# Lambda block: nine of sixteen output tiles over ScalarE and GpSimd, four T buffers, one PSUM buffer for both content products

**Profile.** One profiled execution on the slowest core, in us unless ns is written; L12 is line 12 of the kernel. 1 busy time (PEld: TensorE's weight loads), 2 busy tenths in 40 slices (PEclk: granted clock), 3 DMA queues, 4 the chain that ended last, 5 costly groups with the idle time before them and its releaser, 6 DMA issues.

```text
span 5062.8 us, 120727 instructions
## 1 busy us (share of the span) xinstructions
PE 4606.1 (91%) x49366; PEld 2722.9 (54%) x49366; DVE 3032.9 (60%) x4759; ACT 2228.5 (44%) x2752; POOL 744.0 (15%) x433
## 2 busy tenths in 40 slices
PE   4899999999999899999999998999999999999997
PEld 2555555555555555555555555555555555555554
DVE  4466665665655665656656656656566566566564
ACT  1444444444444444444444444444444444444443
POOL 0011110111111111111111111111111111111111
PEclk8899999999999999999999999999999999999998
DMA  3778777788777787777787777887777877778776
GB/s 96 220 258 293 261 233 255 260 267 293 229 248 266 260 289 266 230 254 253 264 295 233 247 261 252 292 269 229 256 253 264 299 239 241 259 256 289 265 228 225
DMA packets 537175, 1284.17 MB, mean 254 GB/s; under 512 B 43049, under 2 KB 225325, under 8 KB 528557
## 3 DMA queue, kind: packets, MB, share of 16 engines
q1 hardware_dynamic: 471276, 1017.22, 62.3%
q10 hardware_dynamic: 65472, 260.05, 14.0%
HBM read 844.79 MB, written 432.33 MB: 252 GB/s over the span
## 4 chain that ended last, share of the span: by engine, by line
PE 73%; DVE 12%; issue 8%; ACT 5%; SPq 1%; DMA 0%; DVEq 0%; ACTq 0%; POOL 0%; POOLq 0%
PE ring L525 18%; PE ring L651 15%; PE ring L506 15%; PE ring L581 10%; PE ring L605 5%; PE ring L532 4%; DVE ring L1028 3%; DVE S L1024 2%; PE ring L537 2%; PE ring L615 2%; ACT region L700 2%; ACT region L791 2%; DVE region L979 1%; DVE region L700 1%; PE ring L515 1%
## 5 line engine op out<-in xcount | busy, mean ns | idle before, releaser
L700 ACT COPY region<-ring 126x1024 f32<-126x1024 f32 x1120 | 1102.6, 1015 | 1129.8 <-PE ring L506 1121.6
L581 PE MATMUL ring<-h,w3T 128*128 128x512 f32 x2048 | 999.1, 631 | 112.4 <-DVE S L1024 79.8
L700 DVE COPY region<-ring 126x1024 f32<-126x1024 f32 x416 | 507.2, 1219 | 694.7 <-PE ring L506 694.7
L506 PE MATMUL ring<-Qt,Ep 96*126 96x256 bf16 x5120 | 831.6, 304 | 96.0 <-ACT region L700 71.2
L525 PE MATMUL ring<-X,w1e 128*128 128x512 f32 x2048 | 908.8, 597 | 3.2 <-DVE w1e L899 3.2
L651 PE MATMUL ring<-region,V 126*32 126x128 f32 x24576 | 865.3, 286 | 20.9 <-issue 20.9
L651 PEld LDWEIGHTS ring<-region,V 126*32 126x32 f32 x24576 | 674.1, 114 | 238.3 <-issue 231.6
L506 PEld LDWEIGHTS ring<-Qt,Ep 96*126 96x126 bf16 x5120 | 616.9, 150 | 327.5 <-issue 156.7
L581 PEld LDWEIGHTS ring<-h,w3T 128*128 128x128 f32 x2048 | 383.1, 198 | 534.9 <-issue 380.0
L525 PEld LDWEIGHTS ring<-X,w1e 128*128 128x128 f32 x2048 | 385.0, 191 | 469.5 <-issue 466.2
L873 DVE BATCH_NORM_STATS2 st<-X 128x6 f32<-128x512 f32 x1024 | 621.5, 678 | 1.7 <-DMA X<-x_dram 1.7
(11 more groups left out here) (127 smaller groups left out, 2974.4 us busy)
## 6 DMA issues: line engine op xcount, KB each, us to landing
X<-x_dram SPq DMA_DIRECT2D x132, 2048.0 KB, 20.3
out_dram<-X SPq DMA_DIRECT2D x512, 512.0 KB, 7.9
X<-x_dram ACTq DMA_DIRECT2D x124, 2048.0 KB, 10.5
Qt<-q_parts SPq DMA_DIRECT2D x768, 128.0 KB, 3.2
V<-v_windows SPq DMA_DIRECT2D x96, 1024.0 KB, 10.2
lambda_sums<-S SPq DMA_DIRECT2D x64, 1024.0 KB, 4.0
h<-lambda_sums SPq DMA_DIRECT2D x256, 256.0 KB, 4.9
q_parts<-region SPq DMA_DIRECT2D x128, 256.0 KB, 3.7
```

The costliest lines, as they stand in the source:

```text
L506: last = nc.tensor.matmul(dst[0:TROWS, i * 256:(i + 1) * 256], taps(u, xo, yo), Q[:, :, xo * BLK + yo, :], start=(i % 2 == 0), stop=True, ...
L581: last = nc.tensor.matmul(dst[:, yb * HALF:(yb + 1) * HALF], w3T[:, t, :], src, start=True, stop=True)
L700: return engine_copy(dst, src)
```

**Timings so far.**

| what | before |
|---|---|
| median of 3 runs | 5059.17 us (5052.83 to 5062.59) |
| time of the profiled execution | 5064.58 us |
| its span | 5062.8 us |
| TensorE busy (matmul) | 4606.1 us, 91% |
| VectorE busy | 3032.9 us, 60% |
| ScalarE busy | 2228.5 us, 44% |
| GpSimd busy | 744.0 us, 15% |
| mean granted TensorE clock | 0.932 |
| chain that ended last | TensorE 73%, VectorE 12%, issue 8%, ScalarE 5% |

**Computes.**

```python
h = relu(bn1(conv1x1(gn(x), conv1_w)))            # 512 -> 128 channels
q = bn(conv1x1(h, q_w)); k = conv1x1(h, k_w); v = bn(conv1x1(h, v_w))   # 4 heads x 16, 16, 32
pos = conv_general_dilated(v, emb, padding=7)      # 15 x 15 taps, for each of 16 keys
k = softmax(k, axis=1)
content_lambda = einsum('bkm,bvm->bkv', k, v)
out = einsum('bhkn,bkv->bhvn', q, content_lambda) + einsum('bhkn,bkvn->bhvn', q, pos)
h = bn3(conv1x1(relu(bn2(out)), conv3_w))          # 128 -> 512 channels
return x + relu(h + gn(x))                         # gn: group norm over 32 groups
```

**Change tried.** The tiles of two VectorE passes go from ten to seven, and those over ScalarE and GpSimd from six to nine; eight of these are among the tiles 4 to 15. T gets four buffers instead of two, the new ones in the place of h1. The copy of the content lambda goes from VectorE to ScalarE. The split into three bf16 parts keeps its intermediate value in PSUM instead of in SBUF (`clt`). `cp` takes the PSUM buffer of `cl`, and with it the round of the buffers behind it shifts. The content product reads blocks next to each other and writes them permuted. The first sum of the softmax of a chunk goes ahead of the next chunk's q; ScalarE and VectorE wait for GpSimd's last addition at the head of `lam`. VectorE moves weights 5 and 7 of unit 0 instead of 1 and 5.

```diff
-BY_DVE = {0: (1, 5), 1: (1, 3, 5), 2: (1, 3), 3: (3,), 4: (3,), 5: (1, 3, 5, 7)}
+BY_DVE = {0: (5, 7), 1: (1, 3, 5), 2: (1, 3), 3: (3,), 4: (3,), 5: (1, 3, 5, 7)}
-VEC_TILES = [0, 2, 3, 5, 7, 8, 10, 12, 13, 15]
+VEC_TILES = [0, 2, 3, 6, 9, 12, 15]
 def placed(order, first=0):
...
             out[name] = 2 + int(name[3:]) % 2
+        elif name == "cp":
+            out[name] = out["cl"]
         else:
             out[name] = n % 4
             n += 1
...
-        T = S[:, :, :].rearrange("p h n -> p (h n)").rearrange("p (i n) -> p i n", i=2)
+        T = [S[:, 0:2, :].rearrange("p h n -> p (h n)"), S[:, 2:4, :].rearrange("p h n -> p (h n)"), h1[:, 0, :], h1[:, 1, :]]
...
             def content(half):
                 for k in range(4):
                     for c in range(NCH):
-                        nc.tensor.matmul(bank_of(k)[c * DV:(c + 1) * DV, :], CLp[:, :],
-                                         Qg[:, :, c, half * 32:half * 32 + 32, 4 * k:4 * k + 4]
-                                         .rearrange("p h n b -> p b h n"),
+                        nc.tensor.matmul(bank_of(k)[c * DV:(c + 1) * DV, :]
+                                         .rearrange("p (b h n) -> p h n b", b=4, h=HEADS), CLp[:, :],
+                                         Qg[:, :, c, half * 32:half * 32 + 32, 4 * k:4 * k + 4],
                                          start=True, stop=False, skip_group_check=True)
...
             def relu_half(b, n):
-                nc.scalar.activation(T[:, i % 2, :], T[:, i % 2, :], ACT.Relu,
+                nc.scalar.activation(T[i % 4], T[i % 4], ACT.Relu,
...
             def lam(b, with_next):
                 act.wait_ge(v_out, b * 64 + 64)
+                act.wait_ge(pool_out, b * NPOOL + HEAD)
...
+            def keys_out(at, im):
+                act.wait_ge(cl_full, im + 1)
+                nc.scalar.copy(clS, ring[at["cl"]][96:96 + DK, 0:DV]).then_inc(cl_ready, 1)
...
             def lam(chain, b, with_next):
                 dve.wait_ge(v_out, b * 64 + 64)
+                dve.wait_ge(pool_out, b * NPOOL + HEAD)
...
                 if kind == "q":
+                    if j:
+                        softmax_sum(chain, im, j - 1)
...
                     nc.vector.tensor_tensor(k, k, spread, ALU.subtract).then_inc(kmax_done, 1)
-                    if j:
-                        softmax_sum(chain, im, j - 1)
...
-                if name == "cl":
-                    dve.wait_ge(cl_full, im + 1)
-                    nc.vector.tensor_copy(clS, src[96:96 + DK, 0:DV]).then_inc(cl_ready, 1)
-                else:
-                    dve.wait_ge(cp_full, im + 1)
-                    chain(nc.vector.tensor_copy(clh[:, :], src[0:KG, 0:DV]))
-                    chain(nc.vector.scalar_tensor_tensor(clt[:, :], clh[:, :], mask[:, 0:1], src[0:KG, 0:DV],
-                                                         ALU.mult, ALU.add))
-                    chain(nc.vector.tensor_copy(clh[:, :], clt[:, :]))
-                    chain(nc.vector.scalar_tensor_tensor(clt[:, :], clh[:, :], mask[:, 1:2], clt[:, :],
-                                                         ALU.mult, ALU.add))
-                    nc.vector.tensor_copy(CLp[:, :], clt[:, :]).then_inc(clp_ready, 1)
+                dve.wait_ge(cp_full, im + 1)
+                left = src[0:KG, 0:DV]
+                chain(nc.vector.tensor_copy(clh[:, :], left))
+                chain(nc.vector.scalar_tensor_tensor(left, clh[:, :], mask[:, 0:1], left, ALU.mult, ALU.add))
+                chain(nc.vector.tensor_copy(clh[:, :], left))
+                chain(nc.vector.scalar_tensor_tensor(left, clh[:, :], mask[:, 1:2], left, ALU.mult, ALU.add))
+                nc.vector.tensor_copy(CLp[:, :], left).then_inc(clp_ready, 1)
...
                 if n in POOL_TILES:
                     i = POOL_TILES.index(n)
-                    if i >= 2:
-                        dve.wait_ge(pool_out, b * NPOOL + HEAD + i - 1)
-                    else:
+                    if i >= 4:
+                        dve.wait_ge(pool_out, b * NPOOL + HEAD + i - 3)
+                    elif i < 2:
                         dve.wait_ge(h_out[1], b * 16 + 16)
-                    nc.vector.scalar_tensor_tensor(T[:, i % 2, :], X[:, j, t, :], rcur[:, t:t + 1],
+                    nc.vector.scalar_tensor_tensor(T[i % 4], X[:, j, t, :], rcur[:, t:t + 1],
                                                    src[:, :], ALU.mult, ALU.add).then_inc(half_sum, 1)
...
-                nc.gpsimd.tensor_tensor(X[:, j, t, :], X[:, j, t, :], T[:, i % 2, :], ALU.add).then_inc(pool_out, 1)
+                nc.gpsimd.tensor_tensor(X[:, j, t, :], X[:, j, t, :], T[i % 4], ALU.add).then_inc(pool_out, 1)
```

More of the change, by code:

```diff
@@ L162, in lambda_block @@
         clh = sb("clh", [KG, DV], BF16)
-        clt = sb("clt", [KG, DV])
         CLp = sb("CLp", [KG, DV], BF16)
@@ L817, in _ @@
                     lead(name, AT_PRO, 0)
+                elif name == "cl":
+                    keys_out(AT_PRO, 0)
                 elif name[0] in "cqk" and name[1] in "0123":
@@ L826, in _ @@
                         lead(name, AT_MIX, b + 1)
+                    elif name == "cl":
+                        keys_out(AT_MIX, b + 1)
                     elif name[0] in "cqk" and name[1] in "0123":
@@ L1051, in mixed @@
                         gn_bias(at, im)
-                    elif name in ("cl", "cp"):
+                    elif name == "cp":
                         content(chain, name, at, im)
```

**Outcome.** The kernel now needs 4.7% less time.

The changed kernel takes 4817.4 us (4815.82 to 4822.45) against 5057.15 us (5052.83 to 5062.59) for the kernel before, timed beside it: the ratio is 0.9527, with 0.9511 to 0.9544 as its 95% interval. That is 240 us less.

A forecast was written before the change was run, and what follows sets the result against it. VectorE draining PSUM was taken to bound the stretch from the output tiles to the content product. About 6.5 us less 1 to 1.5 us for transfers left 5.2 us in 31 iterations, 160 us: 4900 us, range 4850 to 4975.

The forecast's parts named there:

- VectorE sets the pace from tile 4 on: Second half's output tiles to content product, 37.1 us: VectorE draining PSUM is the limit, busy 12.08 of the first 12.4 us.
- 3.85 us per image off for three passes: Output tiles: three tiles per image go from two VectorE passes of 1.284 us to one, so 3.85 us leave.
- The wait ahead of tile 12: Tile 12 took tile 11's just-drained PSUM buffer; TensorE's 2.95 us wait and slow return (2.84 against 1.98 us) should go.
- 6.5 us to the end of tile 15: Output tiles: with fewer passes and shifted buffers, VectorE ends tile 15 about 6.5 us earlier per image.
- the weight tail as before: After tile 15: the 9.8 us of weight moves stay as long, as ScalarE and VectorE alternate over two buffers.
- The permuted content product counted as nothing: Content product: its new permuted read and write pattern was given no gain at all.
- 1 to 1.5 us per image lost to transfers: Taken off the gain: DMA share is already 0.97 to 1.08, and the next image's x may reach the statistics late.
- 5.2 us per image: Net gain left after the deduction for transfers, in each of 31 iterations, 160 us; the last image gives a few more.

**Why the prediction had the direction and missed the size.**

**The main cause of the measured 240 us.** The output tiles are drained sooner. The part of an iteration from the first conv1 of the next image to the first content product, which holds these tiles, went from 85.73 to 77.31 us: 8.4 us, in 31 iterations 261 us. The rest of an iteration (halves 1 and 2, from the first content product to the second and from there to the next image) took 0.63 us more. Put into the kernel before alone, the new order of the PSUM buffers (both small content products in one) brought it from 5057.15 to 4938.46 us, about half of the gain. Three VectorE passes fewer, put in alone, gave nothing (5064.44 us). With the three passes put back into the changed kernel, that part was 3.1 us longer, so their time counts there. The difference is in good part the split of the content lambda, which the changed kernel keeps in PSUM; that rests on the length of two instructions in the traces, as the split in PSUM was not run by itself.

**VectorE sets the pace from tile 4 on: half right.** The prediction took VectorE, which drains PSUM, as what sets the pace, and 3.85 us per image off for three passes. VectorE was busy 12.08 of the first 12.40 us and is busy 12.16 of 12.37 us now, when TensorE is busy all of them too. But the prediction did not price the small VectorE copies between the passes, which split the content lambda into its bf16 parts. With the new passes alone on the kernel before, two of these steps of 0.18 and 0.25 us within SBUF became 1.65 and 2.21 us as a mean, because GpSimd's additions then ran at the same time: each step ended 0.04 us after an addition. That took back 3.44 of the 3.85 us. In the changed kernel the same steps read or write PSUM and take 0.19 and 0.25 us beside a running GpSimd. The Trainium skill says in "SBUF — State Buffer", in the summary of rules for kernel authors, that when VectorE is in two-port mode, or has two SBUF inputs while the GpSimd operation reads SBUF, the second of the two to start is blocked until the first is done. This trace agrees for the step with two SBUF inputs: 2.28 us beside an addition, against 0.25 us. The kernel before already had such a pair, a softmax step that takes 1.67 us beside a GpSimd operation and 0.29 us without one.

**The wait ahead of tile 12: right, and mis-sized as a part.** The prediction named TensorE's wait of 2.95 us until the buffer of tile 11 was drained, and its slow return from it. By itself the new order was worth 3.1 us of the part with the tiles and 0.8 us behind it, and TensorE's time at 1.2 GHz in that part fell from 9.4 to 7.2 us per image.

**6.5 us to the end of tile 15, and the weight tail as before: too small.** As a mean over 30 images tile 15 ended 7.8 us earlier, and the time from there to the content product, which the prediction left as it was, fell from 7.09 to 6.47 us. Together that is 8.4 us. Time at 1.2 GHz in this part fell from 9.4 to 3.7 us per image. Put back one at a time, the old passes cost 3.1 us here, the old order of the buffers 2.3 us and the keys' copy on VectorE 0.8 us; which of the other parts give the remaining 2.2 us stays open.

**The permuted content product counted as nothing: wrong.** It went from 3.84 to 1.90 us where the clock is 2.4 GHz. With it alone the kernel before fell by 51 us, to 5006.08 us. The old product took 3.84 us at either clock, which could have been read from the trace of the kernel before: the clock did not set it. The old pattern read one bf16 value every 32 bytes and wrote neighbours; the new one reads four values next to each other and writes in steps of 512 bytes. As only the reads became denser, the gain must come from them. The Trainium skill says in "SBUF — State Buffer", in "Door 1: The DMA port swizzle", that two or more reads of a 16-byte line are needed for full bandwidth. The halved time agrees. The Trainium skill says in the same section of "SBUF — State Buffer" that a non-contiguous pattern in PSUM slows matmuls down significantly. Here the product with the sparse writes is the faster one, and the measurement decides; whether these writes cost something by themselves no run shows.

**1 to 1.5 us per image lost to transfers: right in kind, too small.** The product should have made the second half 1.9 us shorter, and yet all that is behind the first content product became 0.63 us longer, so some 2.5 us per image were given back. The x loads used to start with the content product and now start 6.6 us after it in the image compared; VectorE's wait for x rose from 1.7 to 197.9 us. With half of the bytes of x left out the changed kernel took 4732.66 us, 85 us or 2.8 us per image less. This limit also explains why undoing one part of the change cost little: 15 us for the passes, 3 us for the buffers, 17 us for the product, 1 us for the keys' copy (the 3 and the 1 us are within the spread of the changed kernel), each with 146.9 to 147.3 us per image against 146.80 us. With half of x left out, the three passes put back cost 159 us instead of 15; 3.0 us per image of it lie in the part with the tiles, and another 2.2 us behind the first content product are unexplained.

In sum, the prediction had 5.2 us per image. The measured 7.8 us are 8.4 us in front of the content product, 1.9 us in the product, less 2.5 us, which are put down to late x. The failed steps are the zero for the product, which is worth 1.9 us, and the 6.5 us for the tiles and their tail, which are 8.4 us. They outweigh the loss to transfers, which was taken too small as well.

**What to carry to other kernels.**

Price each part of a change from both sides. Undoing a part of a kernel that has reached its next limit shows nearly nothing, where adding the same part to the kernel before can show its worth: 3 us against 119 us here for one PSUM buffer. Neither side showed the worth of the passes (15 us undone, nothing when added), as a limit stood in the way in each; there the stretches of the trace showed it. If work moves to GpSimd, look for the small VectorE copies within SBUF that will run beside it, as they can take back all that was moved. If a matmul takes the same time at both clocks, as the old product did, try the order of its reads.

**What the runs showed of the hardware that was not expected.**

- A VectorE step on 96 x 32 elements with two SBUF inputs took up to 2.28 us beside a GpSimd addition. With one of its inputs in PSUM it took 0.25 us beside such an addition.
- 16 matmuls of 512 columns took 3.84 us at 1.2 and at 2.4 GHz with bf16 reads 32 bytes apart, and 3.60 and 1.90 us with four neighbours at a time.
- The changed kernel with half of the x loads and the old ten tiles of two passes had 12.6 us at the low clock per image between the two content products, against 7.2 us with the old tiles and all of x. The kernel with less to move was 59 us slower (4891.51 against 4832.26 us). The cause is open.
